# Adjacency from 16-bit one-hot rows and three 16-bit weight pieces, with the pairs' fields reloaded tile by tile

## The chip, the cores and the metric

The kernel runs on one core of a Trainium2 chip. The metric is the device time of one execution in microseconds. Each time is the median of several executions, and one further execution was taken by the hardware profiler; all rows below come from that one.

## The reference

The input is a graph of 6250 nodes with 256 channels and 206250 weighted edges (`src`, `dst`, `edge_weight`, sorted by `dst`). The output is `x` plus a GNN branch and an attention-like mixer on the normalized `x`, and then a mixture of 8 experts on top. The GNN branch holds two of these, with the same graph:

```python
def _hconv(x, src, dst, ew, w1, b1, w2, b2, g, b):
    h = jax.nn.relu(x @ w1 + b1)
    msg = ew[:, None] * h[src]
    agg = jax.ops.segment_sum(msg, dst, num_segments=x.shape[0])
    h = agg @ w2 + b2
    return jax.nn.relu(_bn(h, g, b))
```

The change is in how `agg` is made the first time.

## The kernel before, in words

The edges are cut into chunks of 128. The last 200 groups of four chunks (`G` = 8 groups for each of `T` = 25 tiles) are gathered row by row from `h` in DRAM. The edges that lead to the first 3200 destinations (`ND`) are not gathered: for them a dense piece of the adjacency matrix is built, one tile of 128 destinations at a time, and multiplied with `h`, which lies whole in SBUF as 49 blocks of 128 rows.

`start_stage` (L144) normalizes `x`, makes the first `h`, sorts out where each destination's edges begin, and fetches the edges of two destinations (a pair) into one row of `run`. PE turns the three fields of the pairs (low 7 bits of the source, key, weight) through PSUM in 13 runs (L447 to L452), and ACT copies them to `m.keys` (bf16) and `m.pair_ew` (float32) in SBUF (L375 to L380). The key of an edge is which of the pair's two destinations it leads to, times 49, plus its source's block.

`conv_stage` (L535) runs twice. With `building` it makes the adjacency, stores it to DRAM (`d.adj`) and uses it. The second time it loads it again. A tile of the building stage has 64 pairs, in 8 batches of `PB` = 8 pairs:

- DVE, `hot` (L833): for one batch, three tensor_tensor instructions in float32. L846 compares each edge's key with 0 to 97 (`KEYS` = 98), L847 its low bits with 0 to 127, and L849 multiplies the first result by the edge's weight. The field is one value for a pair and partition, read with a step of 0.
- PE, `make` (L703): for each of the 8 pairs one product of `low_hot` (128x128, loaded as weights) and `key_hot` (128x98), in float32. The trace has two load and matmul instructions for each float32 product. PE waits for `hot_ready` of the batch and for ACT to have emptied one of two PSUM buffers.
- ACT, `move` (L647): copies the batch from PSUM to the adjacency tile in SBUF. SP stores it to DRAM (L583).
- PE, `apply` (L713): 49 products of a block of the adjacency tile with a block of `h`, in float32.
- PE, `group` (L692): for each of the tile's 8 groups of gathered rows, 8 products with `sel`, in float32.

The order on PE is written out by hand: groups 0, 1, 2, each followed by two, three and three batches (`BUILD_AT`), then groups 3 to 6 with the 49 products in pieces (`APPLY_AT`), group 7, and two transposes of the result (L730). DVE has its own written order (`HOT_AT`): batches 4 to 7 of the tile in groups 0 and 1, two each, and the first four batches of the next tile in groups 4 to 7, one each. Around them stand `select` (four instructions of 64 elements, L821), `add` (L830, which waits for PE's group) and the copy of the indices (L815) for the group four later. `AHEAD` = 4 batches of one-hot rows can stand ready. POOL issues four gathers (L630) for each group, once its indices are copied; four groups have buffers.

Of the kernel before, what the change touches and what calls it, by code (L numbers as in the profile page):

```python
# [12 lines left out]
P = 128  # L13
# [23 lines left out]
PB = 8  # L37
# [7 lines left out]
assert BATCHES == G and BATCHES % AHEAD == 0 and PAIRS + AHEAD * PB <= RUNS * P  # L45
BUILD_AT = {0: (0, 1), 1: (2, 3, 4), 2: (5, 6, 7)}
APPLY_AT = {3: (0, 10), 4: (10, 20), 5: (20, 30), 6: (30, 40), 7: (40, 49)}
HOT_AT = {0: (4, 5), 1: (6, 7), 4: (8,), 5: (9,), 6: (10,), 7: (11,)}

# [94 lines left out]
def start_stage(nc, d, m):  # L144
# [3 lines left out]
    with ExitStack() as ctx:  # L148
# [21 lines left out]
        good = sb("good", [P, 1])  # L170
        count_f = sb("count_f", [1, 1])
        all_ones = sb("all_ones", [P, P])
# [17 lines left out]
        bad_summed, fields_turned, fields_out = sem("bad_summed"), sem("fields_turned"), sem("fields_out")  # L190
        ctx.callback(clear_semaphores, nc, used)
# [3 lines left out]
        mark.two_p, mark.dst = 2, 12  # L195
# [7 lines left out]
        high = found[:, :, :]  # L203

# [4 lines left out]
        def _(dve):  # L209
# [94 lines left out]
            mark.slots = step.n  # L304

# [3 lines left out]
            step(nc.vector.tensor_scalar(good[:, :], m.bad[:, :], -1.0, 1.0, ALU.mult, ALU.add))  # L309
# [4 lines left out]
            step(nc.vector.tensor_scalar(m.ew[:, :], m.ew[:, :], good[:, :], None, ALU.mult))  # L314
            mark.weights = step.n
            dve.wait_ge(fields_out, RUNS)
            step(nc.vector.tensor_scalar(m.pair_ew[:, :], m.pair_ew[:, :], good[:, :], None, ALU.mult))

        @block.sync
        def _(sp):  # L320
# [25 lines left out]
            sp.dma_start(d.spans[3:4, :], extra_sum).then_inc(spans_moved, 16)  # L346
            sp.wait_ge(spans_moved, 112)

        @block.scalar
        def _(act):  # L350
# [24 lines left out]
            for k in range(RUNS):  # L375
                act.wait_ge(fields_turned, k + 1)
                n = min(P, PAIRS + AHEAD * PB - k * P)
                turned_fields = fields_psum[:, k % 2, 0:3 * P].rearrange("p (f e) -> p f e", f=3)
                act.activation(m.keys[:, :, k * P:k * P + n], turned_fields[:, 0:2, 0:n], ACT.Copy)
                act.activation(m.pair_ew[:, k * P:k * P + n], turned_fields[:, 2, 0:n], ACT.Copy).then_inc(fields_out, 1)  # L380

        @block.gpsimd
        def _(pool):
# [9 lines left out]
            step(pool.tensor_copy(m.iota[:, :], iota_i[:, :]))  # L393
            step(pool.iota(offsets_i[:, :], [[W, N // W + 2]], base=0, channel_multiplier=0))
# [140 lines left out]
def conv_stage(nc, d, m, building):  # L535
# [6 lines left out]
    with ExitStack() as ctx:  # L542
# [33 lines left out]
        def _(sp):  # L576
            if building:
                sp.sem_inc(k.adj_free, 1)
                with sp.Fori(0, T) as t:
                    for i in range(BATCHES):  # L580
                        sp.wait_ge(k.moved, t * BATCHES + (i + 3))
                        piece = slice(i * PB * KEYS, (i + 1) * PB * KEYS)
                        sp.dma_start(d.adj[bass.ds(t, 1), :, piece].squeeze(0), adj[0][:, piece]).then_inc(k.adj_stored, 16)  # L583
                    sp.wait_ge(k.adj_stored, t * (16 * BATCHES) + 16 * BATCHES)
                    sp.sem_inc(k.adj_free, 1)
            else:
# [55 lines left out]
        def _(act):  # L642
# [12 lines left out]
            def copy_out(t):  # L655
                act.wait_ge(out_ready, t + 1)
                nc.scalar.activation(out_sb[:, :], out, ACT.Copy).then_inc(out_copied, 1)
# [33 lines left out]
        def _(pe):  # L691
# [11 lines left out]
            def make(t, i):  # L703

                pe.wait_ge(k.hot_ready, t * BATCHES + (i + 1))
                pe.wait_ge(k.moved, t * BATCHES + (i + 1))
                for q in range(PB):
                    at = q % (PB // 2) * KEYS
                    last = nc.tensor.matmul(k.made[:, i % 2, q // (PB // 2), at:at + KEYS], k.low_hot[:, i % AHEAD, q, :],  # L709
                                            k.key_hot[:, i % AHEAD, q, :], start=True, stop=True)  # L710
# [96 lines left out]
        def _(dve):  # L807
# [24 lines left out]

            def hot(t, i):  # L833

                s = i % AHEAD
                pairs = bass.ds(t * PT + i * PB, PB)
                dve.wait_ge(k.built, t * BATCHES + (i + 1))

                def field(f, width):
                    part = m.pair_ew[:, pairs] if f == 2 else m.keys[:, f:f + 1, pairs].squeeze(1)  # L840
# [1111 lines left out]
```

## Time and profile before

| | us |
|---|---|
| median of 3 runs (lowest, highest) | 4005.59 (3998.91, 4011.25) |
| the profiled execution | 4008.28 |
| its span, first to last instruction | 4006.7 |
| PE busy over the span | 3454.7 (86%) |
| DVE busy | 2178.0 (54%) |
| POOL busy | 2056.0 (51%) |
| ACT busy | 800.5 (20%) |

The building stage takes about a third of the span, from near 200 us to near 1500 us. PE's busy time is that of pipelined matmuls, whose durations overlap: what one costs is read from start to start. "Idle before" in square brackets is how long the engine had stood still before the row's first instruction, and what ended it.

### The profile page before, as it was taken

The page shows a single profiled execution, that of the slowest core. Times are in us where ns is not written, and L with a number is a line of the kernel's source. Part 1 is how long each engine was busy: PE and PEld are TensorE (multiplying, and loading weights), DVE is VectorE, ACT ScalarE, POOL GpSimd, SP SyncE. Part 2 cuts the span into 40 slices and gives each one's busy share as a digit, 9 for nine tenths or more (in the row PEclk, how much of TensorE's full clock was granted, in tenths as well). Part 3 has the DMA queues.
Part 4 walks back from the last instruction along what each step waited for, and adds up shares of the span by engine and source line. Part 5 has one row for each costly group of instructions (what it writes and reads, how often), then busy time and mean ns, then how long its engine had stood idle before and what let it go on. Part 6 is the DMA issues. An engine that isn't in the chain of part 4 may idle for free. (4 is left out here: it accounts for less than half of the span.)

```text
span 4006.7 us, 70707 instructions
## 1 busy us (share of the span) xinstructions
PE 3454.7 (86%) x22183; PEld 3236.4 (81%) x22184; DVE 2178.0 (54%) x5241; ACT 800.5 (20%) x1466; POOL 2056.0 (51%) x1904
## 2 busy tenths in 40 slices
PE   0789999999999996799999999999847388989990
PEld 0589999999999993589889989888536388989990
DVE  5776666666666664533333333333266466566665
ACT  0211111111111114310111001011154233323330
POOL 1167777777777750366666666666104412021144
PEclk9889999999999997899999999999867599989995
DMA  4444444444444433544555444454224321121136
GB/s 118 154 139 147 146 143 145 143 144 146 142 144 144 147 120 136 205 159 158 174 177 165 161 159 160 159 178 141 99 83 165 131 74 60 60 78 60 39 106 197
DMA packets 234277, 541.39 MB, mean 135 GB/s; under 512 B 45721, under 2 KB 132664, under 8 KB 230624
## 3 DMA queue, kind: packets, MB, share of 16 engines
q0 software_dynamic: 92416, 254.60, 21.4%
q1 hardware_dynamic: 137693, 281.47, 19.7%
q10 hardware_dynamic: 4072, 4.40, 0.4%
q14 instruction: 80, 0.66, 0.1%
q8 instruction: 16, 0.26, 0.0%
HBM read 384.73 MB, written 155.56 MB: 135 GB/s over the span
## 5 line engine op out<-in xcount | busy, mean ns | idle before, releaser
L630 POOL DMA_INDIRECT sb_build_rows<-h,sb_build_idx x800 | 949.0, 1186 | 344.2 <-issue 197.1
L630 POOL DMA_INDIRECT sb_reload_rows<-h,sb_reload_idx x800 | 768.8, 961 | 537.0 <-DVE sb_reload_idx L815 319.3
L723 PE MATMUL ps_reload_out<-sb_h,sb_reload_adj 128*128 128x256 f32 x2450 | 596.8, 396 | 0.0
L723 PEld LDWEIGHTS ps_reload_out<-sb_h,sb_reload_adj 128*128 128x128 f32 x2450 | 562.4, 304 | 21.8 <-issue 11.7
L723 PE MATMUL ps_build_out<-sb_h,sb_build_adj 128*128 128x256 f32 x2450 | 572.7, 390 | 0.0
L723 PEld LDWEIGHTS ps_build_out<-sb_h,sb_build_adj 128*128 128x128 f32 x2450 | 548.4, 304 | 0.0
L699 PEld LDWEIGHTS ps_reload_part<-sb_reload_sel,sb_reload_rows 128*128 128x128 f32 x3200 | 386.7, 193 | 32.8 <-issue 29.2
L699 PEld LDWEIGHTS ps_build_part<-sb_build_sel,sb_build_rows 128*128 128x128 f32 x3200 | 383.1, 193 | 29.7 <-issue 27.1
L699 PE MATMUL ps_build_part<-sb_build_sel,sb_build_rows 128*128 128x64 f32 x3200 | 382.7, 273 | 26.9 <-DMA sb_build_rows<-h,sb_build_idx 26.9
L699 PE MATMUL ps_reload_part<-sb_reload_sel,sb_reload_rows 128*128 128x64 f32 x3200 | 384.2, 274 | 22.6 <-DVE sb_reload_sel L821 20.8
L709 PE MATMUL ps_build_made<-sb_build_key_hot,sb_build_low_hot 128*128 128x98 f32 x3200 | 376.3, 277 | 0.0
L709 PEld LDWEIGHTS ps_build_made<-sb_build_key_hot,sb_build_low_hot 128*128 128x128 f32 x3200 | 367.2, 193 | 0.8
L830 DVE TENSOR_TENSOR sb_agg<-ps_reload_part,sb_agg 128x128 f32 x200 | 58.4, 292 | 494.5 <-PE ps_reload_part L699 436.7
L1690 PE MATMUL ps_ex_out<-sb_ex_w_high,sb_ex_hT_high 128*128 128x256 f32 x832 | 248.9, 299 | 47.0 <-DVE sb_ex_hT_low L1737 47.0
L1679 PE MATMUL ps_ex_hidden<-sb_ex_xT_high,sb_ex_w_high 128*128 128x256 f32 x832 | 238.5, 287 | 20.4 <-DVE sb_ex_w_low L1728 13.9
L653 ACT ACTIVATE sb_build_adj<-ps_build_made 128x784 f32<-128x784 f32 x200 | 164.8, 824 | 417.1 <-PE ps_build_made L709 417.1
L847 DVE TENSOR_TENSOR sb_build_low_hot<-sb_keys,sb_iota 128x1024 f32<-128x1024 f32 (+1 forms) x204 | 247.9, 1215 | 0.0
L821 DVE TENSOR_SCALAR sb_reload_sel<-sb_iota,sb_dst,sb_ew 128x64 f32<-128x64 f32 x804 | 200.1, 330 | 76.7 <-issue 73.3
L1690 PE MATMUL ps_ex_out<-sb_ex_w_low,sb_ex_hT_high 128*128 128x256 f32 x832 | 241.1, 290 | 0.0
L1690 PE MATMUL ps_ex_out<-sb_ex_w_high,sb_ex_hT_low 128*128 128x256 f32 x832 | 241.0, 290 | 0.0
L1572 POOL CAST sb_ex_w_high<-sb_raw 128x2048 fp32r<-128x2048 f32 x7 | 13.3, 1903 | 442.0 <-PE ps_ex_out L1690 435.3
L1679 PE MATMUL ps_ex_hidden<-sb_ex_xT_low,sb_ex_w_high 128*128 128x256 f32 x832 | 237.7, 286 | 0.0
(314 smaller groups left out, 5156.3 us busy)
## 6 DMA issues: line engine op xcount, KB each, us to landing
adj<-sb_build_adj SPq DMA_DIRECT2D x200, 392.0 KB
sb_reload_adj<-adj SPq DMA_DIRECT2D x25, 3136.0 KB, 11.5
sb_raw<-W POOLq DMA_DIRECT2D x14, 1024.0 KB, 7.2
sb_ex_x<-routed SPq DMA_DIRECT2D x54, 256.0 KB, 2.7
expert_out<-sb_ex_y SPq DMA_DIRECT2D x52, 256.0 KB, 2.2
sb_build_rows<-h,sb_build_idx POOLq DMA_INDIRECT x800, 3.3
sb_reload_rows<-h,sb_reload_idx POOLq DMA_INDIRECT x800, 2.8
h<-sb_h SPq DMA_DIRECT2D x98, 128.0 KB, 1.7
```

What stands on the lines that cost most here:

```text
L630: pool.indirect_dma_start(rows[:, s, c, :], None, d.h[:, :], bass.IndirectOffsetOnAxis(ap=idx[:, s, c:c + 1], axis=0)).then_inc(gathered[s ...
L653: nc.scalar.activation(to, k.made[:, i % 2, :, 0:PB // 2 * KEYS], ACT.Copy).then_inc(k.moved, 1)
L699: last = nc.tensor.matmul(part[s % 2][:, b, :], rows[:, s, c, b * P:(b + 1) * P], sel[:, s % 2, c, :], start=c == 0, stop=c == GC - 1)
L709: last = nc.tensor.matmul(k.made[:, i % 2, q // (PB // 2), at:at + KEYS], k.low_hot[:, i % AHEAD, q, :], k.key_hot[:, i % AHEAD, q, :], st ...
L723: last = nc.tensor.matmul(out, blocks(s)[:, :, i], m.h[:, i, :], start=i == 0, stop=i == NT - 1)
L821: last = nc.vector.tensor_scalar(sel[:, s % 2, c, :], m.iota[:, 0:W], m.dst[:, at], m.ew[:, at], ALU.is_equal, ALU.mult)
L830: nc.vector.tensor_tensor(to, part[j % 2][:, :, :], to, ALU.add).then_inc(added, 1)
L847: nc.vector.tensor_tensor(k.low_hot[:, s, :, :], field(0, P), steps(P), ALU.is_equal).then_inc(k.hit, 1)
L1572: pool.tensor_copy(x.w1[s][0], m.raw1).then_inc(m.w_high, 1)
L1679: last = nc.tensor.matmul(hidden[:, h, :], w1[still][:, c, h * P:(h + 1) * P], xT[moving][:, c, :], start=c == 0 and k == 0, stop=c == CB ...
L1690: last = nc.tensor.matmul(out[:, a, :], hT[still][:, h, a * P:(a + 1) * P], w2[moving][:, h, :], start=h == 0 and k == 0, stop=h == HB - 1 ...
```

## The change

The one-hot rows become bf16. The weight of an edge becomes three bf16 numbers whose sum it is: the weight rounded, the rest rounded, and what is left. So `hot` has five DVE instructions: low bits, key, and three products of the key's row with a piece of the weight. `make` has three bf16 products for each pair, summed in PSUM, in place of one in float32. The fields of all pairs (5 for each, in bf16) no longer stay in SBUF: the start stage writes them to `d.fields` in DRAM, SP loads one tile's at a time, and DVE copies each value twice side by side into `k.twice` once a tile (`dup`), so that an instruction reads two equal neighbours and then the same two again. The factor `good`, which clears the dense part if the graph isn't as supposed, moves from the weights to ACT's copy of the result.

```diff
@@ start_stage, vector
+            for k in range(RUNS):
+                full = fields_psum[:, k % 2, 2 * P:3 * P].rearrange("p (b q) -> p b q", q=PB)
+                left = rest[:, k % 2, :].rearrange("p (b q) -> p b q", q=PB)
+                high_ew, mid_ew, low_ew = (of_run(k)[:, :, 2 + piece, :] for piece in range(3))
+                dve.wait_ge(high_out, k + 1)
+                nc.vector.tensor_tensor(left, full, high_ew, ALU.subtract).then_inc(rest_out, 1)
+                dve.wait_ge(rest_out, 2 * k + 1)
+                nc.vector.tensor_copy(mid_ew, left).then_inc(rest_out, 1)
+                dve.wait_ge(rest_out, 2 * k + 2)
+                nc.vector.tensor_tensor(low_ew, left, mid_ew, ALU.subtract).then_inc(fields_out, 1)
...
-            dve.wait_ge(fields_out, RUNS)
-            step(nc.vector.tensor_scalar(m.pair_ew[:, :], m.pair_ew[:, :], good[:, :], None, ALU.mult))
@@ start_stage, sync
+            sp.wait_ge(fields_out, RUNS)
+            sp.dma_start(d.fields[:, 0:(T + 1) * TILE_FIELDS], by_tile).then_inc(fields_stored, 16)
+            sp.dma_start(d.fields[:, (T + 1) * TILE_FIELDS:], by_tile[:, 0:TILE_FIELDS]).then_inc(fields_stored, 16)
+            sp.wait_ge(fields_stored, 32)
@@ start_stage, scalar
-                act.activation(m.keys[:, :, k * P:k * P + n], turned_fields[:, 0:2, 0:n], ACT.Copy)
-                act.activation(m.pair_ew[:, k * P:k * P + n], turned_fields[:, 2, 0:n], ACT.Copy).then_inc(fields_out, 1)
+                turned_fields = fields_psum[:, k % 2, 0:3 * P].rearrange("p (f b q) -> p b f q", f=3, q=PB)
+                act.activation(of_run(k)[:, :, 0:3, :], turned_fields, ACT.Copy).then_inc(high_out, 1)
@@ conv_stage, sync
+                load_fields(0)
+                sp.wait_ge(k.duped, 1)
+                load_fields(1)
                 sp.sem_inc(k.adj_free, 1)
                 with sp.Fori(0, T) as t:
...
+                    sp.wait_ge(k.duped, t + 2)
+                    load_fields(t + 2)
                     sp.wait_ge(k.adj_stored, t * (16 * BATCHES) + 16 * BATCHES)
@@ conv_stage, scalar, copy_out
+                nc.scalar.activation(out_sb[:, :], out, ACT.Copy, scale=m.good[:, :]).then_inc(out_copied, 1)
@@ conv_stage, tensor, make
                 for q in range(PB):
                     at = q % (PB // 2) * KEYS
+                    for piece in range(3):
+                        last = nc.tensor.matmul(k.made[:, i % 2, q // (PB // 2), at:at + KEYS], k.low_hot[:, i % AHEAD, q, :],
+                                                k.key_hot[:, i % AHEAD, piece, q, :], start=piece == 0, stop=piece == 2)
@@ conv_stage, vector
+            def dup(t):
+                dve.wait_ge(k.fields_loaded, t * 16 + 16)
+                dve.wait_ge(k.hot_ready, t * BATCHES + 1)
+                nc.vector.tensor_copy(k.twice[:, :, :], k.fields[:, :].unsqueeze(2).to_broadcast([P, TILE_FIELDS, 2])).then_inc(k.duped, 1)
...
+                def field(f, n, width):
+                    part = k.twice[:, (b * FIELDS + f) * PB:(b * FIELDS + f + n) * PB, :]
+                    return part.unsqueeze(2).to_broadcast([P, n * PB, width // 2, 2])
...
+                nc.vector.tensor_tensor(halves(k.low_hot[:, s, :, :]), field(0, 1, P), steps(P), ALU.is_equal).then_inc(k.hit, 1)
+                dve.wait_ge(k.hot_ready, t * BATCHES + (i + 1))
+                nc.vector.tensor_tensor(halves(hits), field(1, 1, KEYS), steps(KEYS), ALU.is_equal).then_inc(k.hit, 1)
                 dve.wait_ge(k.hit, t * (2 * BATCHES) + (2 * i + 2))
-                nc.vector.tensor_tensor(keys, keys, field(2, KEYS), ALU.mult).then_inc(k.hot_ready, 1)
+                for piece in range(3):
+                    last = nc.vector.tensor_tensor(halves(k.key_hot[:, s, piece, :, :]), halves(hits), field(2 + piece, 1, KEYS), ALU.mult)
+                last.then_inc(k.hot_ready, 1)
@@ build_parts
+    k.low_hot = sb("low_hot", [P, AHEAD, PB, P], BF16)
+    k.key_hot = sb("key_hot", [P, AHEAD, 3, PB, KEYS], BF16)
```

`dup(0)` runs ahead of the first four batches, `dup(t + 1)` in group 3 of tile t (`DUP_AT`). `halves` and `steps` read the rows as pairs of neighbours.

## Rows read from the trace of the kernel before

**Rows 1.** Busy time in one window: us; PE, PEld, DVE, ACT, POOL; clock

```profile
231.82:1494.62 1262.80, 1262.80 (x8816) 1259.44 (x8815) 863.54 (x1813) 172.79 (x223) 932.05 (x786) 1.00 0.46 145
```

**Rows 2.** Line L730: count, duration, first and last start

```profile
L730 PE MATMUL ps_build_out<-sb_ident,sb_build_out_sb x50: 272/276/280, 273.3 to 1495.0; 128*128 128x128 f32 x50
```

**Rows 3.** PE in order of time, one tile: start, us, instructions

```profile
731.64 1.90 PE L699 MATMUL ps_build_part<-sb_build_sel,sb_build_rows 128*128 128x64 f32 x16
733.38 3.76 PE L709 MATMUL ps_build_made<-sb_build_key_hot,sb_build_low_hot 128*128 128x98 f32 x32
736.98 1.92 PE L699 MATMUL ps_build_part<-sb_build_sel,sb_build_rows 128*128 128x64 f32 x16
738.74 5.55 PE L709 MATMUL ps_build_made<-sb_build_key_hot,sb_build_low_hot 128*128 128x98 f32 x48
744.12 1.92 PE L699 MATMUL ps_build_part<-sb_build_sel,sb_build_rows 128*128 128x64 f32 x16
745.88 5.65 PE L709 MATMUL ps_build_made<-sb_build_key_hot,sb_build_low_hot 128*128 128x98 f32 x48
751.37 1.92 PE L699 MATMUL ps_build_part<-sb_build_sel,sb_build_rows 128*128 128x64 f32 x16
753.13 4.75 PE L723 MATMUL ps_build_out<-sb_h,sb_build_adj 128*128 128x256 f32 x20
757.72 1.89 PE L699 MATMUL ps_build_part<-sb_build_sel,sb_build_rows 128*128 128x64 f32 x16
```

**Rows 4.** DVE in order of time, the same tile

```profile
735.51 0.97 DVE L846 TENSOR_TENSOR sb_build_key_hot<-sb_keys,sb_iota 128x784 f32<-128x784 f32 x1 [1.11 <-PE ps_build_made L709]
736.40 1.22 DVE L847 TENSOR_TENSOR sb_build_low_hot<-sb_keys,sb_iota 128x1024 f32<-128x1024 f32 x1
737.76 0.97 DVE L849 TENSOR_TENSOR sb_build_key_hot<-sb_build_key_hot,sb_pair_ew 128x784 f32<-128x784 f32 x1
738.65 0.97 DVE L846 TENSOR_TENSOR sb_build_key_hot<-sb_keys,sb_iota 128x784 f32<-128x784 f32 x1
...
741.83 0.29 DVE L830 TENSOR_TENSOR sb_agg<-ps_build_part,sb_agg 128x128 f32 x1
...
749.38 0.29 DVE L830 TENSOR_TENSOR sb_agg<-ps_build_part,sb_agg 128x128 f32 x1
```

**Rows 5.** POOL in order of time, then groups (mean ns, idle before)

```profile
699.62 0.95 POOL L630 DMA_INDIRECT sb_build_rows<-h,sb_build_idx  x1 [1.23 <-DVE sb_build_idx L815]
...
738.88 1.57 POOL L630 DMA_INDIRECT sb_build_rows<-h,sb_build_idx  x1 [0.31 <-issue]
742.97 0.95 POOL L630 DMA_INDIRECT sb_build_rows<-h,sb_build_idx  x1 [2.52 <-DVE sb_build_idx L815]
...
750.52 0.95 POOL L630 DMA_INDIRECT sb_build_rows<-h,sb_build_idx  x1 [1.23 <-DVE sb_build_idx L815]
...
L630 POOL DMA_INDIRECT sb_build_rows<-h,sb_build_idx x800 | 949.0, 1186 | 344.2 <-issue 197.1
L630 POOL DMA_INDIRECT sb_reload_rows<-h,sb_reload_idx x800 | 768.8, 961 | 537.0 <-DVE sb_reload_idx L815 319.3
```

**Rows 6.** Groups by line: busy us, mean ns of one

```profile
L270 DVE TENSOR_TENSOR sb_h<-ps_acc,sb_b_first 128x256 f32 x44 | 18.5, 421 | 1.8 <-PE ps_acc L440 1.4
...
L272 DVE TENSOR_SCALAR sb_h<-sb_h x44 | 13.0, 296 | 1.5
```

**Rows 7.** ACT, then DVE in order of time, end of the start stage

```profile
183.72 0.38 ACT L379 ACTIVATE sb_keys<-ps_fields_psum 128x256 bf16<-128x256 f32 x1 [15.57 <-PE ps_fields_psum L451]
...
192.70 1.07 DVE L317 TENSOR_SCALAR sb_pair_ew<-sb_pair_ew,sb_good 128x1632 f32<-128x1632 f32 x1 [7.36 <-ACT sb_pair_ew L380]
199.22 10.58 DVE L808 MEMSET sb_agg<- 128x12628 f32 x1 [5.45 <-issue]
```

**Rows 8.** DMA issues: count, KB each, median us to landing

```profile
sb_reload_adj<-adj SPq DMA_DIRECT2D x25, 3136.0 KB, 11.5
...
sb_rt_xT<-xT SPq DMA_DIRECT2D x7, 896.0 KB, 5.3
```

More of the change, by code:

```diff
@@ L44 @@
 AHEAD = 4
-assert BATCHES == G and BATCHES % AHEAD == 0 and PAIRS + AHEAD * PB <= RUNS * P
+FIELDS = 5
+TILE_FIELDS = PT * FIELDS
+assert BATCHES == G and BATCHES % AHEAD == 0 and PAIRS + PT == RUNS * P
 BUILD_AT = {0: (0, 1), 1: (2, 3, 4), 2: (5, 6, 7)}
@@ L169, in start_stage @@
         bad_parts, bad = sb("bad_parts", [P, 8]), sb("bad", [P, 1])
-        good = sb("good", [P, 1])
         count_f = sb("count_f", [1, 1])
+        rest = sb("rest", [P, 2, P])
+        fields = sb("fields", [P, RUNS * P // PB, FIELDS, PB], BF16)
         all_ones = sb("all_ones", [P, P])
@@ L203, in start_stage, with of_run @@
         high = found[:, :, :]
+        def of_run(k):
+            return fields[:, k * P // PB:(k + 1) * P // PB, :, :]
         def by_pair(v):
@@ L308, in _ @@
             step(nc.vector.tensor_scalar(m.bad[:, :], bad[:, :], 1.0, None, ALU.min))
-            step(nc.vector.tensor_scalar(good[:, :], m.bad[:, :], -1.0, 1.0, ALU.mult, ALU.add))
+            step(nc.vector.tensor_scalar(m.good[:, :], m.bad[:, :], -1.0, 1.0, ALU.mult, ALU.add))
             step(nc.vector.tensor_scalar(count_f[:, :], m.bad[0:1, :], float(NG - 1), 1.0, ALU.mult, ALU.add))
@@ L393, in _ @@
             step(pool.tensor_copy(m.iota[:, :], iota_i[:, :]))
+            step(pool.tensor_copy(m.steps[:, :], iota_i[:, :]))
             step(pool.iota(offsets_i[:, :], [[W, N // W + 2]], base=0, channel_multiplier=0))
@@ L843, in steps @@
                 def steps(width):
-                    return m.iota[:, 0:width].unsqueeze(1).to_broadcast([P, PB, width])
-                keys = k.key_hot[:, s, :, :]
-                nc.vector.tensor_tensor(keys, field(1, KEYS), steps(KEYS), ALU.is_equal).then_inc(k.hit, 1)
-                nc.vector.tensor_tensor(k.low_hot[:, s, :, :], field(0, P), steps(P), ALU.is_equal).then_inc(k.hit, 1)
+                    return m.steps[:, 0:width].rearrange("p (k e) -> p k e", e=2).unsqueeze(1).to_broadcast([P, PB, width // 2, 2])
@@ new lines, in halves @@
+                def halves(v):
+                    return v.rearrange("p q (k e) -> p q k e", e=2)
+                hits = k.key_hit[:, :, :]
+                dve.wait_ge(k.duped, t + (1 if i < BATCHES else 2))
+                nc.vector.tensor_tensor(halves(k.low_hot[:, s, :, :]), field(0, 1, P), steps(P), ALU.is_equal).then_inc(k.hit, 1)
+                dve.wait_ge(k.hot_ready, t * BATCHES + (i + 1))
+                nc.vector.tensor_tensor(halves(hits), field(1, 1, KEYS), steps(KEYS), ALU.is_equal).then_inc(k.hit, 1)
@@ L971, in build_parts @@
     k = Named()
-    k.low_hot = sb("low_hot", [P, AHEAD, PB, P])
-    k.key_hot = sb("key_hot", [P, AHEAD, PB, KEYS])
+    k.low_hot = sb("low_hot", [P, AHEAD, PB, P], BF16)
+    k.key_hot = sb("key_hot", [P, AHEAD, 3, PB, KEYS], BF16)
+    k.key_hit = sb("key_hit", [P, PB, KEYS], BF16)
+    k.fields, k.twice = sb("fields", [P, TILE_FIELDS], BF16), sb("twice", [P, TILE_FIELDS, 2], BF16)
+    k.fields_loaded, k.duped = sem("fields_loaded"), sem("duped")
     k.made = ps("made", [P, 2, 2, NODE_CHUNK])
```

32 lines of the change are left out of this document (17 added, 15 removed).

## The prediction

> **What bounds the kernel now.** I read the page for the largest groups first, then one window over the 24 whole tiles of the stage that builds the adjacency (`conv_stage` with `building`), because all edits but those of the start stage lie there. In that window the reader is to see PE busy for all 1262.80 us at a granted clock of 1.00, which is the 2.4 GHz level, while DVE has 863.54 us and ACT 172.79 us [rows 1]. So the stage is PE's: what it costs is what PE executes, unless something else becomes late. Its period comes from the transposes of L730, two a tile: from 273.3 to 1495.0 us are 24 tiles, 50.9 us each [rows 2]. 25 tiles are 1273 of the 4006.7 us.
>
> Then I laid one tile out by time. On PE, a group of L699 is 16 instructions in 1.76 us (736.98 to 738.74), and the making of a batch is 16 instructions too, for 8 products in float32: 32 in 3.60 us (733.38 to 736.98), 48 in 5.38 us (738.74 to 744.12), so 0.112 us an instruction and 1.79 us a batch [rows 3]. A tile has eight batches, 14.4 us. The group moves 64 columns in each instruction and the batch 98, at 0.110 and 0.112 us: the pace does not follow the columns, so the load of 128x128 weights sets it. (L723 moves 256 columns and needs 4.59 us for 20, 0.23 us each [rows 3]; there the columns set it.)
>
> DVE is the close second. From 735.51 it works without a pause to 749.38: four batches of one-hot rows and one `add` between them [rows 4]. PE makes batches 5, 6 and 7 from 745.88 at 1.79 us each, so it wants the last one at 749.46, and the last multiply of that batch ends just ahead of the `add` of 749.38. The cover is nil. Whatever PE gains in making batches it can keep only as far as DVE delivers earlier.
>
> POOL is the close third. One tile's gathers are 28 from 699.62 to 740.45, without a wait for data, then four from 742.97 to 749.3; its only waits for DVE's indices are 2.52 and 1.23 us [rows 5]. That is 47.2 us of work in a period of 50.9.
>
> **PE's part of the change.** 8 products by 2 float32 instructions become 8 by 3 pieces by one bf16 instruction, each with its load: 24 for 16. No row shows a 16-bit load. Bounds: it is no faster in a row than the 0.110 us of the 64-column group, which gives 24 x 0.112 = 2.69 us a batch (0.90 more, 7.2 us a tile); or the load all but vanishes and 98 columns count alone. From L723, 0.23 us for 256 columns in two passes is 0.45 ns a column and pass; a single bf16 pass of 98 columns is then 0.044 us, 1.06 us a batch (0.73 less, 5.8 us a tile). I take half of 0.112 plus a little, 0.058 us, an estimate: the load sets the pace now, and its operand has half the bytes. That is 1.40 us a batch, 0.39 less, and 3.1 us a tile less work for PE. The break-even is 1.79 / 24 = 0.075 us.
>
> The Trainium skill, in "TensorE: Matmul & The Clock Gate", section "Weight-path perf modes — Fast Weight Load (FWL) and DoubleRow", says that loads of 128 weights that are not FP32 use a wider path. That would put the batch at the lower bound; no row here shows it. The same page, section "Back-to-back issue gap", gives about 81 ns for a sustained bf16 pair at N=128. By that a batch would take 1.94 us and the change would lose on PE; it is the mild end of rival B.
>
> **DVE's part.** Now a batch is L846, L847, L849 with 0.97, 1.22, 0.97 us; the next batch starts 3.14 us later [rows 4]. The following instruction starts 0.09 us before the end of the one ahead (738.65 against 738.73), and one that waits for it 0.14 us after (736.40 + 1.22 = 737.62 to 737.76). 1024 elements in 1.22 and 784 in 0.97 us fit 0.15 us fixed and 1.04 ns an element. The change has five for three: 1024, then four of 784 (the hit and three products). At one element per 1.04 ns the batch takes (1.22 - 0.09) + (0.97 + 0.14) + 3 x 0.88 = 4.88 us. At half of that per element, 0.68 and 0.56 us, it takes 0.59 + 0.70 + 3 x 0.47 = 2.70 us. That rate exists on this DVE: L272 puts 256 elements through in 0.296 us where L270 needs 0.421 [rows 6], but with one float32 source, and L270 reads PSUM; for two 16-bit sources there is no row, so both ends stay. I take 2.70, since every operand is 16-bit and in pairs that lie side by side, which is what the doubled fields are for. It is 0.43 us less a batch: five instructions eat most of what the halved rate gives.
>
> The Trainium skill, "Vector Engine (DVE) Microarchitecture Reference", section 5.1 on performance modes, lets a tensor_tensor run two elements a cycle when all operands have two bytes and step 1 in the innermost dimension, and reports rate one for a single element read again and again. By it the doubled fields reach the fast rate and the sum is mine; without the doubling it would be rival A's.
>
> **The tile afterwards.** Built batch 0 releases DVE 0.39 us earlier: 735.1 for 735.51. Four batches at 2.70, and the `add`, index and selection between (735.51 to 749.38 less 4 x 3.14, so 1.3 us), put the end of batch 7 near 747.2 and the next `add` right behind. PE has by then made batches up to 6 (742.1 for 744.12 at its third group, 743.9 to 746.7 for batches 5 and 6), waits half a microsecond, makes batch 7 until 748.7, and starts its fourth group there for 751.37. Gain 2.6 us a tile. With the fastest loads it is 3.2 and no more, since DVE delivers then. In the remaining half tile PE takes 6.35 us a group (751.37 to 757.72 [rows 3]), DVE about 1.2 + 2.7 us: covered; at 4.88 it is 6.1, just covered. POOL's 47.2 us and two hand-overs of about 0.3 us allow 47.8, under the 48.3 that come out; the gathers' DVE contention (1186 ns a gather here, 961 in the reload stage, where DVE makes no one-hot rows [rows 5]) I leave as it is. 25 x 2.6 = 65 us less, and between 0 and 80 with these covers.
>
> Small edits in the loop at nothing: the duplication, 640 elements once a tile, at most 0.8 us at full rate, sits in group 3 behind batch 7, where DVE waits on PE anyway; queued behind it are that group's `add` and index, and POOL, at the gathers of 750.52 then, has eight more to issue before it wants that index [rows 5]. The field load of a tile (80 KB) is issued by SP a whole tile ahead; behind its wait for `duped` stands only the release of the adjacency buffer, wanted half a tile later. The scale operand of `copy_out` delays a transpose that has a PE group (1.8 us) over it. If one of these covers were gone it costs 0.3 to 0.8 us a tile.
>
> **The start stage.** The 13 runs pass from ACT's 183.72 to DVE's L317 at 192.70, and DVE's work ends at 193.77 [rows 7]. New: per run one ACT copy of 384 elements and three dependent DVE steps of 128, priced at 0.29 (the 128x128 from PSUM, rows 4), 0.19, 0.28 and their waits, 0.85 to 1.05 us, nothing beside: PE waits for `fields_out` with two buffers. 13 x 0.95 from 184.3 ends at 196.7. L307 to L314 come behind it, beside the store. The store of 2080 KB: 896 KB take 5.3 us and 3136 KB 11.5 [rows 8], so 8.6 between them. The stage ends near 205.5 for 193.8: +12 us (bounds +8 and +18), in full, since L808 follows the stage's end after 5.45 us in which DVE waits for nothing that the profile shows [rows 7]. The first four batches save 1 us net of the first duplication.
>
> **Sum.** 4008.3 us for the profiled execution, around a span of 4006.7, + 12 - 65 - 1 = 3954; the median of the runs is 2.7 us under the profiled one: 3952.
>
> **The rivals.**
> A, DVE becomes the bound, slower. If two 16-bit sources run at the old rate, the four batches of the tight stretch take 4 x 1.74 = 7.0 us more, less 0.4 for the earlier release and the rest of the batch: the fourth group starts at 757.4, 6.1 us later. 25 x 6.1 + 12 = +165: 4170. It decides from about 3.3 us a batch. For it: no such row exists, and the field operand steps in runs of two. Against: the pattern is made for it. Chance 0.11.
> B, 16-bit loads are not half as long. Above 0.075 us an instruction PE's work grows; at 0.112 it is 7.2 us a tile, 180 + 12: 4200, at the page's figure 4050. For it: the pace ignores columns, so it may ignore the type. Against: half the bytes. Chance 0.11.
> C, the gain is real on PE and DVE but POOL, with more and shorter DVE instructions in its way, keeps the tile within 0.5 to 1.5 us of 50.9: 3980 to 4005. For: only 3.75 us of waiting, and gathers that stretch from 0.95 to 1.57 us beside DVE's one-hot work [rows 5]. Against: DVE's total there falls. Chance 0.10.
> D, loads at the lower bound and gathers that stretch less, so that POOL's floor sinks too, 3.7 to 4.5 us a tile: 3905 to 3925. Chance 0.08.
>
> The forecast has 0.60, own range 3925 to 3985. A measurement tells about 0.3%, 12 us, from no change: faster 0.60 + 0.08 + half of C, 0.73; same 0.06; slower A and most of B, 0.21. The range leaves out A and the dear half of B: 3900 to 4060.
>
> **What would show it.** The L730 transposes 48.3 us apart; 24 made products a batch at 0.058 us; the one-hot instructions of 1024 elements at 0.68 us and of 784 at 0.56; PE waiting for DVE only before batch 7; the memset L808 12 us later. Instructions at 1.22 and 0.97 us mean A, a pair at 0.112 us means B, PE waiting for gathered rows means C.

## The result, and the profile after

The kernel after takes 3897.94 us (median of 4 runs, 3892.08 to 3902.52), the kernel before 4007.78 beside it (4 runs): ratio 0.9728, 95% interval 0.9706 to 0.9751. It is faster, as forecast, but by 110 us where 54 were forecast, and the time lies just under the range of 3900 to 4060. The profiled execution of after, the fastest of its four, took 3892.1 us around a span of 3890.5; against the profiled 4008.3 of before that is 116 us less.

The transposes of the aggregated tile, now L759, give the length of both convolution stages (count, duration, first and last start). The first two rows are the building stage of after and, from before, the reload stage, which no row ahead showed; the third is the reload stage of after.

```profile
L759 PE MATMUL ps_build_out<-sb_ident,sb_build_out_sb x50: 272/278/282, 281.4 to 1418.4; 128*128 128x128 f32 x50
```

```profile
L730 PE MATMUL ps_reload_out<-sb_ident,sb_reload_out_sb x50: 272/273/279, 1718.4 to 2836.0; 128*128 128x128 f32 x50
```

```profile
L759 PE MATMUL ps_reload_out<-sb_ident,sb_reload_out_sb x50: 272/273/282, 1640.1 to 2722.5; 128*128 128x128 f32 x50
```

The building stage has 24 periods of 47.37 us for 50.90 [rows 2]: 84.7 us less. The reload stage, where no instruction was changed, has 1082.4 us for 1117.6: 35.2 us less, and this was nowhere in the forecast. The 24 building tiles in one window (as in rows 1: span, PE, PEld, DVE, ACT, POOL, clock):

```profile
281.40:1418.40 1137.00, 1091.60 (x10083) 1077.95 (x10083) 761.28 (x2160) 169.48 (x216) 893.36 (x760) 1.00 0.49 157
```

PE is no longer busy throughout: it lacks 45.4 us, 1.89 a tile. One tile on PE in order of time (compare rows 3):

```profile
707.98 1.90 PE L727 MATMUL ps_build_part<-sb_build_sel,sb_build_rows 128*128 128x64 f32 x16
709.71 2.24 PE L738 MATMUL ps_build_made<-sb_build_key_hot,sb_build_low_hot 128*128 128x98 bf16 x48
711.79 1.96 PE L727 MATMUL ps_build_part<-sb_build_sel,sb_build_rows 128*128 128x64 f32 x16
713.59 3.41 PE L738 MATMUL ps_build_made<-sb_build_key_hot,sb_build_low_hot 128*128 128x98 bf16 x72
717.67 1.97 PE L727 MATMUL ps_build_part<-sb_build_sel,sb_build_rows 128*128 128x64 f32 x16 [0.67 <-issue]
719.47 2.24 PE L738 MATMUL ps_build_made<-sb_build_key_hot,sb_build_low_hot 128*128 128x98 bf16 x48
722.94 1.22 PE L738 MATMUL ps_build_made<-sb_build_key_hot,sb_build_low_hot 128*128 128x98 bf16 x24 [1.22 <-DVE sb_build_key_hot L889]
724.15 1.97 PE L727 MATMUL ps_build_part<-sb_build_sel,sb_build_rows 128*128 128x64 f32 x16
```

48 of the new instructions take 2.08 us (709.71 to 711.79), 0.0433 us each. From the first group to the fourth it is 16.17 us, where before it was 19.73 (731.64 to 751.37 in rows 3): 3.56 us less, the whole gain of the tile, although two waits of 1.22 and 0.67 us have come in, the second at the third group. The same stretch on DVE (compare rows 4):

```profile
711.04 0.69 DVE L884 TENSOR_TENSOR sb_build_low_hot<-sb_build_twice,sb_steps 128x1024 bf16<-128x1024 bf16 x1 [0.35 <-PE ps_build_made L738]
711.65 0.57 DVE L886 TENSOR_TENSOR sb_build_key_hit<-sb_build_twice,sb_steps 128x784 bf16<-128x784 bf16 x1
712.25 1.52 DVE L889 TENSOR_TENSOR sb_build_key_hot<-sb_build_key_hit,sb_build_twice 128x784 bf16<-128x784 bf16 x3
713.69 0.68 DVE L884 TENSOR_TENSOR sb_build_low_hot<-sb_build_twice,sb_steps 128x1024 bf16<-128x1024 bf16 x1
...
722.81 0.28 DVE L859 TENSOR_TENSOR sb_agg<-ps_build_part,sb_agg 128x128 f32 x1
```

A batch takes 2.65 us (711.04 to 713.69), and four of them with an `add`, an index and a selection fill 711.04 to 722.81 without a pause. PE's last batch starts at 722.94, behind the last multiply. POOL (compare the groups of rows 5):

```profile
L658 POOL DMA_INDIRECT sb_build_rows<-h,sb_build_idx x800 | 938.5, 1173 | 264.0 <-issue 238.4 <-DVE sb_build_idx L844 25.6
```

Last, the end of the start stage, in order of time on DVE and POOL (compare rows 7):

```profile
199.74 0.29 DVE L322 TENSOR_TENSOR sb_fields<-sb_rest,sb_fields 128x128 bf16<-128x128 f32 x1
...
212.28 10.58 DVE L837 MEMSET sb_agg<- 128x12628 f32 x1 [9.74 <-issue]
```

```profile
202.69 1.61 POOL L438 TENSOR_TENSOR sb_dst<-sb_dst,sb_base_f 128x804 f32<-128x804 f32 x1 [84.14 <-DVE sb_ew L332]
```

The memset comes 13.06 us later than before, where 12 were forecast. Why it comes then is another matter (see a_store below).

### The profile page after: what moved, and what is told of

Same layout as the page of the kernel before. It is cut to its first block and busy times, and to the rows that moved or that the text cites. A ratio compares the mean times of both kernels' runs of the same rounds, so it can differ in the third digit from the quotient of the medians.

```text
span 3890.5 us, 74083 instructions
## 1 busy us (share of the span) xinstructions
PE 3307.5 (85%) x23783; PEld 3084.3 (79%) x23784; DVE 2102.3 (54%) x5713; ACT 803.6 (21%) x1453; POOL 2047.5 (53%) x1905
## 5 line engine op out<-in xcount | busy, mean ns | idle before, releaser
L658 POOL DMA_INDIRECT sb_build_rows<-h,sb_build_idx x800 | 938.5, 1173 | 264.0 <-issue 238.4
L752 PE MATMUL ps_reload_out<-sb_h,sb_reload_adj 128*128 128x256 f32 x2450 | 588.4, 392 | 0.0
L752 PE MATMUL ps_build_out<-sb_h,sb_build_adj 128*128 128x256 f32 x2450 | 572.4, 390 | 0.0
L752 PEld LDWEIGHTS ps_reload_out<-sb_h,sb_reload_adj 128*128 128x128 f32 x2450 | 557.5, 304 | 18.3 <-issue 11.7
L752 PEld LDWEIGHTS ps_build_out<-sb_h,sb_build_adj 128*128 128x128 f32 x2450 | 548.1, 304 | 0.0
L889 DVE TENSOR_TENSOR sb_build_key_hot<-sb_build_key_hit,sb_build_twice 128x784 bf16<-128x784 bf16 x612 | 311.5, 563 | 7.1
L738 PE MATMUL ps_build_made<-sb_build_key_hot,sb_build_low_hot 128*128 128x98 bf16 x4800 | 229.7, 207 | 30.4 <-DVE sb_build_key_hot L889 30.4
L738 PEld LDWEIGHTS ps_build_made<-sb_build_key_hot,sb_build_low_hot 128*128 128x128 bf16 x4800 | 220.9, 99 | 36.2 <-DVE sb_build_key_hot L889 34.1
L859 DVE TENSOR_TENSOR sb_agg<-ps_build_part,sb_agg 128x128 f32 x200 | 57.9, 289 | 354.0 <-PE ps_build_part L727 345.3
L1727 PE MATMUL ps_ex_hidden<-sb_ex_xT_high,sb_ex_w_low 128*128 128x256 f32 x832 | 237.3, 285 | 0.0
```

The costliest lines, as they stand in the source:

```text
L658: pool.indirect_dma_start(rows[:, s, c, :], None, d.h[:, :], bass.IndirectOffsetOnAxis(ap=idx[:, s, c:c + 1], axis=0)).then_inc(gathered[s ...
L752: last = nc.tensor.matmul(out, blocks(s)[:, :, i], m.h[:, i, :], start=i == 0, stop=i == NT - 1)
L859: nc.vector.tensor_tensor(to, part[j % 2][:, :, :], to, ALU.add).then_inc(added, 1)
L889: last = nc.vector.tensor_tensor(halves(k.key_hot[:, s, piece, :, :]), halves(hits), field(2 + piece, 1, KEYS), ALU.mult)
L1727: last = nc.tensor.matmul(hidden[:, h, :], w1[still][:, c, h * P:(h + 1) * P], xT[moving][:, c, :], start=c == 0 and k == 0, stop=c == CB ...
```

## What the reload stage gained, and from where

In before's reload stage DVE pauses twice in each pass of its loop over two tiles, for no reason that the profile names. DVE of before, in order of time:

```profile
1959.97 0.98 DVE L821 TENSOR_SCALAR sb_reload_sel<-sb_iota,sb_dst,sb_ew 128x64 f32<-128x64 f32 x4 [6.33 <-issue]
1965.25 0.29 DVE L830 TENSOR_TENSOR sb_agg<-ps_reload_part,sb_agg 128x128 f32 x1 [4.30 <-issue]
```

The waits of before's DVE over the stage, then those of after (line, releaser: us in total, times, longest):

```profile
DVE sb_reload_sel L821 <- issue: 73.1, 22, 6.8
DVE sb_agg L830 <- issue: 57.8, 37, 4.4
```

```profile
DVE sb_agg L859 <- issue: 9.2, 24, 0.5
```

The page's list of DMA queues has a line for the fetching of instructions (packets, MB), before and then after:

```profile
q14 instruction: 80, 0.66, 0.1%
```

```profile
q14 instruction: 25, 0.20, 0.0%
```

So before fetches more program in 55 more packets. Asked for by windows, they lie in the reload stage: first 1718 to 2836 us of before, then 1640 to 2722.5 us of after.

```profile
q14 instruction: 59, 0.48, 0.1%
```

```profile
q14 instruction: 4, 0.03, 0.0%
```

In before one packet starts within the first pause shown above (1953.64 to 1959.97 us) and one within the second (1960.95 to 1965.25). PE was busy for 1096.8 of the 1117.6 us at a granted clock of 0.99; in after it was busy for all 1082.4 us at 1.00. So most of DVE's pauses are hidden, and what is left is 20.8 us in which PE stands still, and 14.4 us more for the same matmuls.

The change put 53 more instructions into DVE's program ahead of this stage; DVE's loop there has 322 instructions (both counted in the program, not in the trace). The theory (theory 1 in the expectations) is that the place of the loop in the program decides whether each pass must fetch it anew. Two runs tested it from both sides.

**b_pad.** Before, with 53 quiet instructions (each a `nop` behind a wait that is already met) at the end of the hidden stage, which makes the second `h` between the two convolution stages:

```diff
                 nc.vector.tensor_scalar(h, h, 0.0, None, ALU.max).then_inc(h_ready, 1)
             tiles(dve, body)
+            for _ in range(53):
+                dve.wait_ge(cleared, 1)
+                dve.nop(nofuse=True)
```

> The kernel before, with 53 quiet DVE instructions (waits that are already met) behind the last instruction of the hidden stage, so that every later DVE instruction stands where it stands in the kernel after; nothing that computes is changed. Theory 1 (the 35 us that the reload stage gained come from where DVE's loop lies in its program, through the fetching of its instructions): the reload stage falls from 1117.6 us between the first and the last L730 transpose to about 1082, the stalls of 6.3 and 4.3 us once a pass of two tiles go, total about 4007 - 35 + 1 = 3973. Rival (the reload stage gained because the buffers in SBUF lie elsewhere, or because the adjacency was made otherwise): the stage stays at 1117, total 4007 to 4009.

Measured: 3976.35 us (median of 4) beside 4010.83 (7 runs): ratio 0.9913, interval 0.9897 to 0.993. The stage, and its fetches:

```profile
L733 PE MATMUL ps_reload_out<-sb_ident,sb_reload_out_sb x50: 272/273/279, 1720.3 to 2802.9; 128*128 128x128 f32 x50
```

```profile
q14 instruction: 25, 0.20, 0.0%
```

1082.6 us, and the stalls are gone: instructions that do nothing make this kernel 34 us faster. The building stage stays at 50.90 us a tile.

**a_pad.** After, with 203 such instructions in the same place (`range(203)`).

> The kernel after, with 203 quiet DVE instructions in the same place, which is 53 short of 256: DVE's later instructions then stand 256 behind their place in the kernel before. Theory 1 in its narrow form (what counts is the place of the loop against blocks of 256 instructions): the reload stage goes back from 1082.4 to about 1117 us, total about 3898 + 35 + 4 = 3937. If placement counts but not in blocks of 256, anything between 1082 and 1117. Rival (SBUF addresses or data): the stage stays at 1082, total about 3902.

Measured: 3941.38 us (median of 4), ratio to before 0.9825, interval 0.9809 to 0.9842.

```profile
L762 PE MATMUL ps_reload_out<-sb_ident,sb_reload_out_sb x50: 272/273/282, 1653.4 to 2767.6; 128*128 128x128 f32 x50
```

```profile
q14 instruction: 82, 0.67, 0.1%
```

1114.2 us, 31.8 of the 35.2 us given back, with the stalls (71.8 us in 22 at the selection) and 82 packets, 59 of them in this stage. The buffers, the data and the matmuls are those of after, so the rival is out: the 35 us do not come from the 16-bit operands or from where the buffers lie.

**b_pad27 and b_pad150.** Before, with 27 and with 150 of them.

> The kernel before with 27 quiet DVE instructions in place of 53, at the same place. The loop of the reload stage has 322 DVE instructions, more than 256. If it stalls only where it touches a third block of 256, the step lies at a shift between 1 and 53: the reload stage takes either 1117 or 1082 us, nothing between. If the stall grows with the distance from a block's edge, 1095 to 1105.

> The kernel before with 150 quiet DVE instructions at the same place. By the theory of blocks of 256, three in four places are good for a loop of 322 instructions (190 of 256), and 53 to 190 all lie among them: the reload stage takes 1082 us, total about 4008 - 35 + 3 = 3976. If 53 was a lucky place and most are bad: 1117.

Measured: 3974.31 and 3985.30 us (one run each, beside 4004.85). The reload stage:

```profile
L733 PE MATMUL ps_reload_out<-sb_ident,sb_reload_out_sb x50: 272/273/279, 1719.2 to 2801.7; 128*128 128x128 f32 x50
```

```profile
L733 PE MATMUL ps_reload_out<-sb_ident,sb_reload_out_sb x50: 272/272/279, 1728.9 to 2811.4; 128*128 128x128 f32 x50
```

1082.5 us both times: it is a step and not a slope, and before stood in the bad part. Shifts of 0 and of 256 (a_pad) are bad; 27, 53, 150, and 70 (a_pre below, 1082.4 us), are good. The 150 waits cost some 9 us themselves, more than the 3 I had put: from the building stage's last transpose to the second memset it is 163.2 us for 154.0.

The Trainium skill, "Runtime: NRT & Kernel Launch", section "Instruction fetch mechanics", says that instructions come in blocks of 256, that an engine other than PE holds two, and that a taken branch to a block outside the two forces a fetch before it goes on. By it a loop of 322 stalls where it touches three blocks, at 65 of 256 starts, an estimate from the page's figures. The runs agree as far as they go: the pauses hold a fetch, the cost is a step, and a shift of 256 is bad again. No run maps the edges, and two bad places do not prove a period.

## Experiments on the building stage

**a_single.** What the doubled fields are for.

```diff
-                    part = k.twice[:, (b * FIELDS + f) * PB:(b * FIELDS + f + n) * PB, :]
-                    return part.unsqueeze(2).to_broadcast([P, n * PB, width // 2, 2])
+                    part = k.twice[:, (b * FIELDS + f) * PB:(b * FIELDS + f + n) * PB, 0:1].squeeze(2)
+                    return part.unsqueeze(2).unsqueeze(3).to_broadcast([P, n * PB, width // 2, 2])
```

> The kernel after, with its one-hot instructions reading the first of each doubled field value again and again (step 0) in place of the pair; the doubled array is still made. If the pair is what gives the fast rate: 1024 elements at about 1.22 us for 0.69, 784 at 0.97 for 0.56, 4.9 us a batch for 2.65, a building tile of 54 to 57 us for 47.4, total about 3898 + 25 x 8 = 4100. If two-byte operands alone give it: no change, 3898.

Measured: 4214.01 us (one run), slower than before. By line (busy us, mean ns), then the window from 600 to 900 us:

```profile
L884 DVE TENSOR_TENSOR sb_build_low_hot<-sb_build_twice,sb_steps 128x1024 bf16<-128x1024 bf16 x204 | 248.7, 1219 | 8.5 <-PE ps_build_made L738 8.4
L886 DVE TENSOR_TENSOR sb_build_key_hit<-sb_build_twice,sb_steps 128x784 bf16<-128x784 bf16 x204 | 197.5, 968 | 0.0
```

```profile
600.00:900.00 300.00, 262.57 (x2108) 256.14 (x2107) 245.07 (x452) 35.34 (x45) 236.80 (x163) 0.87 0.40 126
```

With 16-bit operands alone DVE is as slow as in before (1219 and 968 ns [rows 4]); the pair side by side is what gives 686 and 560. This was rival A, priced at 57.0 us a tile. The tile is 59.74 (301.9 to 1735.7, by 24): with PE pausing for DVE, its granted clock is 0.87 here and not 1.00, which the price had not counted.

The Trainium skill, "Vector Engine (DVE) Microarchitecture Reference", section 5.1, gives the slow rate to one element read again and again and the fast one to step 1; the trace agrees at both (1219 and 686 ns for the same 1024 elements).

**a_one.** Two of three pieces left out on DVE and PE (`for piece in range(1)` in `make` and `hot`).

> The kernel after with two of the three weight pieces left out: one product a batch on DVE and 8 matmuls for 24 on PE, so the adjacency lacks the low bits of its weights. PE's work in a building tile falls by 8 x 16 x 0.0465 = 6.0 us and DVE's by 8 x 2 x 0.47 = 7.5 us. Theory 2 (POOL's gathers set the tile: 32 x (1.173 + 0.30) = 47.1 us): the tile stays at 46 to 47.4 us, PE waits for gathered rows, total 3870 to 3898. Rival (the chain of PE and DVE sets it): the tile falls to 41 to 43 us, total about 3898 - 25 x 5 = 3775.

Measured: 3907.21 us (one run), a tile of 47.79 us. Both theories failed: less work on every engine, and the tile is longer. Four windows of 5 us in one tile show it (span, PE, PEld, DVE, ACT, POOL, clock):

```profile
714.00:719.00 5.00, 3.93 (x57) 3.64 (x55) 4.32 (x10) 2.90 (x4) 3.26 (x4) 1.00 0.61 181
719.00:724.00 5.00, 3.55 (x35) 3.24 (x32) 4.66 (x12) 1.64 (x3) 3.16 (x3) 0.82 0.95 346
724.00:729.00 5.00, 4.28 (x25) 4.12 (x25) 2.95 (x13) 1.72 (x3) 3.78 (x5) 0.50 0.84 301
729.00:734.00 5.00, 5.00 (x16) 4.29 (x16) 2.90 (x9) 0.00 (x0) 3.82 (x4) 0.65 0.54 171
```

PE was busy 3.93 and 3.55 us of 5; then its clock fell to 0.50, the level of 1.2 GHz. The first block of L752 took 6.32 us where the next of the same 20 instructions took 4.73, the group ahead of it 3.65 for 1.89, and the batches and the group before those some 1.0 us more than at 1.00: 4.4 us a tile. PE's work fell by 8 x 16 x 0.0433 = 5.5 us, its waits grew from 1.89 to 3.25 us a tile, and with the clock's 4.4 the gain is gone. Work was taken out of a stretch that waited for other engines, PE paused there, and the clock took most of it back. So this run alone says nothing of who sets the tile in after; three others do.

**a_gath3.** Fewer gathers for POOL.

```diff
+        FETCHED = 3 if building else GC
...
-                    for c in range(GC):
+                    for c in range(FETCHED):
                         pool.indirect_dma_start(rows[:, s, c, :], None, d.h[:, :],
...
-                pe.wait_ge(gathered[s], (g - s) * (16 * GC // SLOTS) + 16 * GC)
+                pe.wait_ge(gathered[s], (g - s) * (16 * FETCHED // SLOTS) + 16 * FETCHED)
...
-                        last = nc.tensor.matmul(part[s % 2][:, b, :], rows[:, s, c, b * P:(b + 1) * P], sel[:, s % 2, c, :],
+                        last = nc.tensor.matmul(part[s % 2][:, b, :], rows[:, s, min(c, FETCHED - 1), b * P:(b + 1) * P], sel[:, s % 2, c, :],
```

> The kernel after, in whose building stage three of a group's four gathers are made and the third one's rows are used twice, so that part of the sums is wrong; 24 gathers a tile for POOL in place of 32, everything else the same. Theory 2 (POOL sets the tile, 32 x (1.173 + 0.30) = 47.1 us): the wait of 0.67 us before the third group goes and the tile falls below 47.37 by that much or more, to 46.7 or less. Rival (the chain of PE and DVE through the four one-hot batches closes on itself, and POOL merely keeps up): the tile stays at 47.2 to 47.5 us.

Measured: 3897.09 us (one run). The transposes of the stage, then PE's waits from 300 to 1400 us (total, times, longest):

```profile
L760 PE MATMUL ps_build_out<-sb_ident,sb_build_out_sb x50: 272/278/282, 279.7 to 1416.6; 128*128 128x128 f32 x50
```

```profile
PE ps_build_made L739 <- DVE sb_build_key_hot L890: 28.1, 23, 1.2
PE ps_build_part L728 <- issue: 15.3, 23, 0.7
```

47.37 us a tile, and both waits as they were. Theory 2 falls. POOL's total had misled me: 32 gathers of 1.173 + 0.30 us are 47.1 in a period of 47.37, and yet nobody waits for them.

**a_128.** What paces the 16-bit products.

```diff
-                    at = q % (PB // 2) * KEYS
+                    at = q % (PB // 2) * P
...
-                        last = nc.tensor.matmul(k.made[:, i % 2, q // (PB // 2), at:at + KEYS], k.low_hot[:, i % AHEAD, q, :],
-                                                k.key_hot[:, i % AHEAD, piece, q, :], start=piece == 0, stop=piece == 2)
+                        last = nc.tensor.matmul(k.made[:, i % 2, q // (PB // 2), at:at + P], k.low_hot[:, i % AHEAD, q, :],
+                                                k.low_hot[:, i % AHEAD, q, :], start=piece == 0, stop=piece == 2)
```

> The kernel after, in which the products of the adjacency move 128 columns of the one-hot array in place of 98 of the key array, so the adjacency is wrong; loads and count of instructions are the same. If the columns set the pace of the 16-bit pair: 0.0465 x 128 / 98 = 0.0607 us an instruction, a batch of 24 in 1.46 us for 1.12. If the load of 128x128 bf16 weights sets it: 0.0465 us still. The tile grows by 8 x 0.34 = 2.7 us in the first case at most, since PE waits 1.9 us a tile now.

Measured: 3903.89 us (one run). PE in order of time:

```profile
713.87 2.84 PE L738 MATMUL ps_build_made<-sb_build_low_hot 128*128 128x128 bf16 x48
716.55 1.95 PE L727 MATMUL ps_build_part<-sb_build_sel,sb_build_rows 128*128 128x64 f32 x16
...
727.39 1.51 PE L738 MATMUL ps_build_made<-sb_build_low_hot 128*128 128x128 bf16 x24 [0.41 <-DVE sb_build_key_hot L889]
```

48 in 2.68 us, 0.0558 each, against 0.0433 at 98 columns: 30 columns cost 0.0125 us, 0.417 ns a column, which is one at 2.4 GHz, and 2.5 ns are left over at either width. The columns pace the pair and the load is hidden. (I had expected 0.0607, from a mean of 0.0465 into which the third batch in a row counts; in the next run that one takes 1.29 us for 1.05. It writes a bank that ACT must first have copied; that this is why is argued, not tested.) PE has 8 x 0.30 = 2.4 us more to do in a tile, and the tile grew by 0.42, to 47.79: most of the rest went into the waits, which fell from 1.89 to 0.40 us a tile.

The Trainium skill, "TensorE: Matmul & The Clock Gate", says in "Weight-path perf modes — Fast Weight Load (FWL) and DoubleRow" that loads of 128 weights that are not FP32 take a wider path, and in "Back-to-back issue gap" about 81 ns for a bf16 pair at N=128 in a stream, and N / 2.4 + 2.5 ns for a matmul whose load is not counted. The first agrees with the trace in that a load that took 0.110 us and more in float32 [rows 3] is hidden behind 0.0433 here. The 81 ns don't: this stream of pairs has 55.8 ns, and 43.3 at 98 columns, which is what the page's other formula gives.

**a_dve1.** DVE lighter, PE as loaded as in after (DVE: `for piece in range(1)`; PE takes `k.key_hot[:, i % AHEAD, 0, q, :]` three times).

> The kernel after, in which DVE makes one of the three weight pieces and PE multiplies by that one three times, so the weights are wrong; PE's 24 instructions a batch stay, DVE has 1.7 us a batch for 2.65. Theory 3 (after the change the four one-hot batches of DVE set the length of a tile's first part, and PE's two waits, 1.22 + 0.67 = 1.89 us, are what they cost): the waits go, the tile is 47.37 - 1.9 = 45.5 us, the granted clock stays 1.00 since PE has no pause, total about 3898 - 47 = 3851. Rival (PE's own work or the gathers set the tile): 47.2 to 47.5 us as before. It also reads the run with one piece in both places: if here the clock is 1.00 and the tile 45.5, the 47.8 us of that run were the clock's.

Measured: 3873.64 us (one run, beside 4004.85). The transposes, then PE in order of time:

```profile
L759 PE MATMUL ps_build_out<-sb_ident,sb_build_out_sb x50: 272/278/282, 281.2 to 1371.1; 128*128 128x128 f32 x50
```

```profile
737.14 2.27 PE L738 MATMUL ps_build_made<-sb_build_key_hot,sb_build_low_hot 128*128 128x98 bf16 x48
739.25 1.96 PE L727 MATMUL ps_build_part<-sb_build_sel,sb_build_rows 128*128 128x64 f32 x16
741.04 3.43 PE L738 MATMUL ps_build_made<-sb_build_key_hot,sb_build_low_hot 128*128 128x98 bf16 x72
744.44 1.97 PE L727 MATMUL ps_build_part<-sb_build_sel,sb_build_rows 128*128 128x64 f32 x16
```

45.41 us a tile, the 45.5 of theory 3, with no pause on PE and the clock at 1.00. (The total is 23 us above the 3851 expected: behind the last L759 transpose the span has 1195.1 us left, where after has 1168.0. The routing there sees other values; that this is the cause is argued. The reading rests on the row of the stage.) POOL's gathers were shorter here too (1024 ns for 1173), but fewer of them changed nothing in a_gath3. So DVE's four batches set the tile in after, and a_one had lost to the clock.

**a_pre.** The same work, in another order: both comparisons of batches 4 to 7 of the next tile are made in groups 4 to 7, where DVE waits. `hot` is split for it into `hit` (the two comparisons) and `weigh` (the three products).

```diff
+EARLY_AT = {4: 12, 5: 13, 6: 14, 7: 15}
...
                         for i in HOT_AT.get(j, ()):
-                            hot(t, i)
+                            if i >= BATCHES:
+                                hit(t, i)
+                            weigh(t, i)
+                        if j in EARLY_AT:
+                            hit(t, EARLY_AT[j])
...
-    k.low_hot = sb("low_hot", [P, AHEAD, PB, P], BF16)
+    k.low_hot = sb("low_hot", [P, BATCHES, PB, P], BF16)
...
-    k.key_hit = sb("key_hit", [P, PB, KEYS], BF16)
+    k.key_hit = sb("key_hit", [P, AHEAD + 1, PB, KEYS], BF16)
```

> A better version by theory 3, with the reference's result: the low one-hot array is kept 8 batches deep and the key hits 5 deep, so that for batches 4 to 7 of the next tile both comparisons are made in groups 4 to 7, where DVE waits, and only the three multiplies (1.41 us a batch for 2.65) are left in groups 0 and 1. Same work for every engine. Theory 3: PE's waits go, 45.5 us a tile, total 3850 to 3855. If POOL's gathers (47.1 us of a tile, stretched by DVE as in the kernel after) now take the bound: 46.9 to 47.2 us, total 3885 to 3895. DVE's reload loop stands 70 instructions behind its place in the kernel before; by theory 1 the reload stage stays near 1082 us there, and goes to 1117 if that place is bad.

Measured: 3893.47 us (median of 4), ratio to before 0.9715, interval 0.9696 to 0.9734: faster than before, and not told apart from after (0.9706 to 0.9751). The waits of PE from 300 to 1400 us, under the row of the stage:

```profile
L760 PE MATMUL ps_build_out<-sb_ident,sb_build_out_sb x50: 272/278/282, 287.3 to 1418.1; 128*128 128x128 f32 x50
```

```profile
PE ps_build_part L728 <- DMA sb_build_rows<-h,sb_build_idx: 28.0, 34, 3.0
```

The waits for DVE went, and waits for gathered rows took their place: 47.12 us a tile, at POOL's 47.1, as the second branch had it; POOL has no pause over 0.3 us there. (PE's granted clock is 0.99 in this stage.) Twenty-four tiles save 6.2 us, and the first transposes come 5.9 us later: 3.4 of them lie behind the memset, where eight batches are compared ahead of the loop, and 2.5 ahead of it, in the start stage, which the edit leaves alone. DVE's runs end that much later there; why stays open. The second bound stood 0.25 us under the first.

**a_store.** The start stage stores the fields in three pieces.

```diff
-            sp.wait_ge(fields_out, RUNS)
-            sp.dma_start(d.fields[:, 0:(T + 1) * TILE_FIELDS], by_tile).then_inc(fields_stored, 16)
...
+            for n, (a, b) in enumerate(((0, 5), (5, 10), (10, RUNS))):
+                sp.wait_ge(fields_out, b)
+                sp.dma_start(d.fields[:, a * of_one:b * of_one], by_tile[:, a * of_one:b * of_one]).then_inc(fields_stored, 16)
...
```

> The kernel after, whose start stage stores the fields in three pieces, after 5, 10 and 13 of the 13 runs, in place of all at the end. If the second memset waits for the store's landing, it comes 4 to 6 us earlier than 212.28, near 207, since only 480 KB are left to store behind the last run. If something else holds it, it stays at 212.

Measured: 3895.40 us (one run). The second memset is at 213.01, not at 207. The last piece lands at about 203.5 (issued at 201.0, 2.5 us), 3 us earlier than in after, and nothing follows from it. What is late in both runs is POOL's L438 (L441 here): it waits for DVE's L332, ends at 204.30 in after and at 205.28 here, and the memset follows 7.98 and 7.73 us later (7.99 in a_pre, 206.79 to 214.78). That this instruction holds the stage is argued from these distances, not tested. What is shown is that an earlier landing does not bring the memset forward, while the forecast had let the memset follow that landing.

## Why the prediction was wrong, step by step

The forecast for the profiled execution was 4008.3 - 54 = 3954, and it took 3892.1, 62 us less (54 less by the medians, 3897.9 for 3952). The terms of the miss:

- **The reload stage, 35.2 us.** This is the step that failed first, a term put at nothing without a reason: "all edits but those of the start stage lie there", in the building stage, and the rest was counted as it stood. Instructions that an edit adds move all later ones of that engine, and the place of a loop has a price of its own, as b_pad and a_pad show. The pauses in before's reload stage were there to be seen.
- **The tile, 22.3 us in 24 periods**: 3.53 us less for 2.6. The failed term is "I take half of 0.112 plus a little, 0.058 us, an estimate". It is 0.0433 us, the forecast's own lower bound of 0.044 ("the load all but vanishes and 98 columns count alone"); a_128 shows that columns set it. In the forecast's own terms a tile gained 0.39 by the earlier release of DVE, 1.76 by DVE's four batches and 0.39 by PE's last batch. Measured are 0.81 (DVE starts 3.06 us behind the first group for 3.87), 2.10 (711.04 to 722.81 for 735.51 to 749.38) and 0.58 (1.21 for 1.79). So about 0.6 of the 0.93 us missed are the loads' and some 0.3 are DVE's stretch, which was also shorter than taken. Rival D had these loads; its sinking gathers did not come (1173 ns for 1186 [rows 5]), and they weren't needed, as a_gath3 shows.
- **The end of the start stage, -1.1 us**: +13.06 for +12. A run took 1.20 us (two in 2.41) for the 0.95 taken, 3.3 us more for 13, and the store landed 6.4 us after its issue for 8.6; the bounds of 8 and 18 held. The sum is near by luck: it ran through the store's landing, and a_store shows that the memset does not follow that. The distance behind it, 5.8 us here and 9.5 in a_store for the 5.45 taken, was not the constant that the sum made of it.
- The first tile gained 1.4 us more than counted, and the stretches between and behind the stages 4.4 us, a thousandth of the time.

What was right: the instructions of DVE (0.69 and 0.56 to 0.57 us for 0.68 and 0.56; 2.65 us a batch for 2.70), PE's wait before batch 7 (1.22 us; that of 0.67 before the third group was not foreseen), and that with the fastest loads DVE delivers last, though at 3.5 and not at "3.2 and no more". The edits in the loop that were priced at nothing show no wait of PE. Rival A was well placed, and dearer than priced; B was refuted by the fast load; C's bound by POOL is real but lies 0.25 us under DVE's. Without the reload stage the execution would have taken 3927, in the forecast's own range of 3925 to 3985.

## What to carry to other kernels

Ahead of a forecast look through the stages that a change does not touch for pauses that nothing explains, once a pass of a long loop, and for fetched instructions in the DMA list; a change of length can remove or bring them, and a few quiet instructions tell such an effect from the edit's own. When an engine's work shrinks, ask who delivers next and whether the engine will now pause, for its clock may take the rest. A producer that is busy for the whole period does not bind it until someone is seen to wait for it.

## What the runs showed that was not expected

- A DVE loop of 322 instructions paused 6.33 + 4.30 us in a pass, with a fetch in each pause, or not at all, by its place: 35 us of a stage of 1117.
- A bf16 product of 98 columns with its own load of 128x128 weights: 0.0433 us; of 128 columns: 0.0558.
- Taking out 5.5 us of PE's work in a tile made the tile 0.4 us longer (a_one): 4.4 us through a clock of 0.50 behind pauses of PE, the rest through longer waits.
- A gather on POOL takes 1173 ns beside three multiplies a batch on DVE, 1024 beside one (a_dve1), and 962 in the reload stage.
